# Attention on one core: products of exponentials and values in two halves, other products at other steps

## The edit

The product with the values is issued in two halves of 256 columns: the first where the whole one stood (i % 4 == 2), the second at the next even step, behind two more units of scores (i % 4 == 0). The first group of each sum of eight stays whole. The helpers of the projections (qk, vp, op) take parts; both parts are issued at the same step, so vp and op are as before, and qk becomes two matmuls of 256 columns. Other work moves to other steps, on PE and on the engine that reads it:

| work | step before | step after |
|---|---|---|
| copy of the sums: ovc(b-1, 1), ovc(b, 0) | 2, 34 | 4, 36 |
| transposes ho(b-1, 1), ho(b, 0) | 8, 40 | 6, 46 |
| otk(b-1, 1), otk(b, 0) on DVE | 8, 40 | 6, 46 |
| transposes ot, copy otr | 12 | 10 |
| layer norm's statistics on DVE | 18 | 16 |
| maxima's transposes mxt(b, 1), mxt(b+1, 0) | 22, 54 | 20, 52 |
| projections qk 0, qk 1 | 28, 36 | 28, 32 |
| projection v | 44 | 46 |
| transposes for the router, features | 40 (last batch 34) | 32 (34) |
| router's product, route | 48 (last batch 38) | 62 (38) |

The output projection op (16) and zt (4) stay. The diff, cut to its core:

```diff
@@ act, the loop @@
+                        if b and i == 4:
+                            ovc(b - 1, 1)
                         if b + 2 < NB and i == 4:
                             ht(b + 2)
-                            if i == 2:
-                                ovc(b - 1, 1)
...
-                        if i == 34:
+                        if i == 36:
                             ovc(b, 0)
@@ pe @@
-                def qk(b, i):
+                def qk(b, i, parts=(0, 1)):
...
-                    e.matmul(PS[:, o, :], Ws[i][:], hT[:], start=True, stop=True).then_inc(*k.inc("qk_mm", b, i))
+                    for c in parts:
+                        m = e.matmul(PS[:, o, 256 * c:256 * c + 256], Ws[i][:], hT[:, 256 * c:256 * c + 256], start=True, stop=True)
+                    if 1 in parts:
+                        m.then_inc(*k.inc("qk_mm", b, i))
...
-                def pv(m):
+                def pv(m, c):
                     b, g, kt = m // 16, m // 4 % 4, m % 4
                     k.wait_ge("oz")
                     k.wait_ge("v_ok", b)
                     k.wait_ge("exp", 4 * m + 3)
                     if m and m % 8 == 0:
                         k.wait_ge("ov", m // 8 - 1)
+                    n = slice(256 * c, 256 * c + 256) if m % 8 else slice(0, 512)
                     for j in range(4):
-                        p = e.matmul(PS[32 * j:32 * j + 18, PVB, :], pair_rows(b, g, j, kt), E[:, m % 4, j, :],
-                                     start=(m % 8 == 0), stop=(m % 8 == 7))
-                    p.then_inc(*k.inc("pv_mm", m))
+                        p = e.matmul(PS[32 * j:32 * j + 18, PVB, n], pair_rows(b, g, j, kt), E[:, m % 4, j, n],
+                                     start=(m % 8 == 0), stop=(m % 8 == 7 and c == 1))
+                    if c or m % 8 == 0:
+                        p.then_inc(*k.inc("pv_mm", m))
...
                         expu(n + 1)
                         if i % 4 == 2 and n > 2:
-                            pv(n // 4 - 1)
+                            pv(n // 4 - 1, 0)
+                        if i % 4 == 0 and n > 4 and (n // 4 - 2) % 8:
+                            pv(n // 4 - 2, 1)
                         if b + 2 < NB and i == 4:
                             zt(b + 2)
-                        if b:
-                            if i == 8:
-                                ho(b - 1, 1)
-                            if i == 12:
-                                ot(b - 1)
-                            if i == 16:
-                                op(b - 1)
-                        if i == 22:
+                        if b and i == 6:
+                            ho(b - 1, 1)
+                        if b and i == 10:
+                            ot(b - 1)
+                        if b and i == 16:
+                            op(b - 1, (0,))
+                        if b and i == 16:
+                            op(b - 1, (1,))
+                        if i == 20:
                             mxt(b, 1)
...
-                pv(16 * NB - 1)
+                pv(16 * NB - 2, 1)
+                pv(16 * NB - 1, 0)
+                pv(16 * NB - 1, 1)
```

More of the change, by code:

```diff
@@ L859, in act @@
                         exp(64 * b + i + 1)
+                        if b and i == 4:
+                            ovc(b - 1, 1)
                         if b + 2 < NB and i == 4:
                             ht(b + 2)
-                        if b:
-                            if i == 2:
-                                ovc(b - 1, 1)
-                            if i == 12:
-                                otr(b - 1)
-                        if i == 22:
-                            rows(b, 1)
[L869 to L873, removed]
-                        if i == 34:
+                        if b and i == 10:
+                            otr(b - 1)
+                        if i == 20:
+                            rows(b, 1)
+                        if b + 2 < NB and i == 28:
+                            qk(b + 2, 0)
+                        if b + 2 < NB and i == 32:
+                            qk(b + 2, 1)
+                        if b + 2 < NB and i == 46:
+                            v(b + 2)
+                        if i == 36:
                             ovc(b, 0)
-                        if b and i == (40 if b < NB - 1 else 34):
+                        if b and i == (32 if b < NB - 1 else 34):
                             features(b - 1)
-                        if b and i == (48 if b < NB - 1 else 38):
+                        if b and i == (62 if b < NB - 1 else 38):
                             logits(b - 1)
+                        if b + 1 < NB and i == 52:
+                            rows(b + 1, 0)
                         if b in (4, 6) and i == 38:
@@ L883, in act @@
                             act_exp(e, k, 2)
-                        if b + 1 < NB and i == 54:
-                            rows(b + 1, 0)
                 ovc(NB - 1, 1)
@@ L951, in dve @@
                             mxr(n // 2)
-                        if b:
-                            if i == 8:
-                                otk(b - 1, 1)
-                            if i == 16:
[L956 to L960, removed]
+                        if b and i == 6:
+                            otk(b - 1, 1)
+                        if b and i == 16:
+                            xo(b - 1)
+                        if b and i == 16:
+                            k.wait_ge("x_a", b - 1)
+                            dve_bn(e, k, "f", b - 1)
+                        if i == 46:
                             otk(b, 0)
@@ L1022, in zt, with vp @@
                     transposes(bank_a(("hT", b)), Z[:].rearrange("p t n -> p (t n)")).then_inc(*k.inc("zt_mm", b))
-                def qk(b, i):
+                def qk(b, i, parts=(0, 1)):
                     k.wait_ge("weff")
                     k.wait_ge("hT", b)
-                    o = bank_a(("qf", b, i))
-                    e.matmul(PS[:, o, :], Ws[i][:], hT[:], start=True, stop=True).then_inc(*k.inc("qk_mm", b, i))
-                def vp(b):
-                    o = bank_a(("v_ok", b))
-                    for t in range(4):
+                    if 0 in parts:
+                        bank_a(("qf", b, i))
+                    o = bank["qf", b, i]
+                    for c in parts:
+                        m = e.matmul(PS[:, o, 256 * c:256 * c + 256], Ws[i][:], hT[:, 256 * c:256 * c + 256], start=True, stop=True)
+                    if 1 in parts:
+                        m.then_inc(*k.inc("qk_mm", b, i))
+                def vp(b, parts=(0, 1)):
+                    if 0 in parts:
+                        bank_a(("v_ok", b))
+                    o = bank["v_ok", b]
+                    for t in range(2 * parts[0], 2 * parts[-1] + 2):
                         m = e.matmul(PS[:, o, t * P:(t + 1) * P], hT[:, t * P:(t + 1) * P], Wv[:], start=True, stop=True)
-                    m.then_inc(*k.inc("v_mm", b))
+                    if 1 in parts:
+                        m.then_inc(*k.inc("v_mm", b))
                 def mxt(b, hf):
@@ L1106, in ot, with op @@
                     transposes(bank_a(("oT", b)), otok[:].rearrange("p t n -> p (t n)")).then_inc(*k.inc("ot_mm", b))
-                def op(b):
+                def op(b, parts=(0, 1)):
                     k.wait_ge("oT", b)
                     k.wait_ge("wog", b)
-                    o = bank_d(("x_a", b))
-                    for t in range(4):
+                    if 0 in parts:
+                        bank_d(("x_a", b))
+                    o = bank["x_a", b]
+                    for t in range(2 * parts[0], 2 * parts[-1] + 2):
                         m = e.matmul(PS[:, o, t * P:(t + 1) * P], oT[:, t * P:(t + 1) * P], WoG[:, b % 2],
                                      start=True, stop=True)
-                    m.then_inc(*k.inc("op_mm", b))
+                    if 1 in parts:
+                        m.then_inc(*k.inc("op_mm", b))
                 k.wait_ge("cs")
@@ L1159, in pe @@
-                        if i == 22:
-                            mxt(b, 1)
[L1161 to L1166, removed]
+                        if b and i == 6:
+                            ho(b - 1, 1)
+                        if b and i == 10:
+                            ot(b - 1)
@@ new lines, in pe @@
+                        if b and i == 16:
+                            op(b - 1, (0,))
+                        if b and i == 16:
+                            op(b - 1, (1,))
+                        if i == 20:
+                            mxt(b, 1)
+                        if b + 2 < NB and i == 28:
+                            qk(b + 2, 0, (0,))
+                        if b + 2 < NB and i == 28:
+                            qk(b + 2, 0, (1,))
+                        if b + 2 < NB and i == 32:
+                            qk(b + 2, 1, (0,))
@@ L1167, in pe @@
+                        if b + 2 < NB and i == 32:
```

(18 more changed lines are left out.)

## What the kernel has to compute

```python
h = _layernorm(x) * (1 + ca) + sa
Q = _lora_linear(h, Wq, bq, Aq, Bq).reshape(8, 512, 16, 8)      # K and V alike
energy = jnp.einsum('nqhd,nkhd->nhqk', Q, K) / jnp.sqrt(8.0)
attn = jax.nn.softmax(energy, axis=-1)
out = jnp.einsum('nhqk,nkhd->nqhd', attn, V).reshape(8, 512, 128)
x = x + ga * _lora_linear(out, Wo, bo, Ao, Bo)
h = _layernorm(x) * (1 + cb) + sb
logits = jnp.einsum('btd,ed->bte', h, w_router)
```

## Baseline

| | before |
|---|---|
| median of 3 runs | 971.08 us |
| profiled execution: its time / its span | 971.25 us / 969.4 us |
| PE busy | 825.5 us (85%) |
| DVE busy | 746.9 us (77%) |
| ACT busy | 614.3 us (63%) |
| chain that ended last: PE / DVE / POOL | 44% / 21% / 13% |
| mean granted clock | 0.915 |

### One profiled run, no edit

How to read it: one execution, slowest core, us unless ns; L and a number is a source line. 1 busy time by engine, 2 the same in 40 slices (tenths; PEclk the granted TensorE clock), 3 DMA queues, 4 the chain that set the end, 5 groups by cost and what they waited for, 6 DMA issues and landing times.

```text
span 969.4 us, 14044 instructions
## 1 busy us (share of the span) xinstructions
PE 825.5 (85%) x4566; PEld 438.3 (45%) x4566; DVE 746.9 (77%) x1560; ACT 614.3 (63%) x1097; POOL 477.8 (49%) x783
## 2 busy tenths in 40 slices
PE   5499999999988988797896999899962937899996
PEld 4232223323312222222374777787751525676664
DVE  6598888888899878882277688878839776999971
ACT  1128888888867867576385677667733754576541
POOL 4702564737366666346364067775658308314221
PEclk9659999999999999899599899999987957899998
DMA  6834736475647374202104166666533100000001
GB/s 200 189 85 154 177 122 167 131 157 146 142 124 166 112 179 112 86 24 106 62 29 170 35 242 213 232 220 205 189 120 145 26 8 1 0 1 1 1 34 54
DMA packets 45076, 110.77 MB, mean 114 GB/s; under 512 B 7806, under 2 KB 20606, under 8 KB 39494
## 3 DMA queue, kind: packets, MB, share of 16 engines
q1 hardware_dynamic: 39436, 98.33, 34.6%
q0 software_dynamic: 4992, 10.36, 3.1%
q10 hardware_dynamic: 576, 1.19, 0.4%
HBM read 57.65 MB, written 51.03 MB: 112 GB/s over the span
## 4 chain that ended last, share of the span: by engine, by line
PE 44%; DVE 21%; POOL 13%; issue 11%; ACT 6%; DMA 3%; SPq 1%; POOLq 0%; ACTq 0%; DVEq 0%
PE PS L1073 11%; POOL yd L1278 9%; PE PS L1062 8%; PE PS L1046 6%; DVE mx L896 5%; DVE cb L2334 3%; PE PS L1028 1%; PE PS L319 1%; PE PS L1083 1%; PE PS L320 1%; PE PS L321 1%; PE PS L2429 1%; PE PS L1017 1%; POOL Gl L1270 1%; ACT E L808 1%
## 5 line engine op out<-in xcount | busy, mean ns | idle before, releaser
L896 DVE TENSOR_REDUCE mx<-PS 128x2 f32<-128x1024 f32 x256 | 305.5, 1220 | 60.4 <-PE PS L1046 58.5
L808 ACT ACTIVATE E<-PS 128x512 f32<-128x512 f32 x512 | 272.4, 597 | 70.7 <-PE PS L1062 66.5
L1062 PE MATMUL PS<-Q,K 51*128 51x512 bf16 x512 | 167.6, 399 | 15.4 <-ACT E L808 7.3
L1046 PE MATMUL PS<-K,Q 48*128 48x512 bf16 x512 | 144.2, 413 | 27.2 <-DVE mx L896 15.7
L1073 PE MATMUL PS<-E,V 128*18 128x512 f32 x1024 | 142.1, 629 | 0.0
L1062 PEld LDWEIGHTS PS<-Q,K 51*128 51x128 bf16 x512 | 37.5, 95 | 175.9 <-ACT E L808 98.8
L1278 POOL DMA_INDIRECT yd<-yt,goes x92 | 96.1, 1045 | 42.3 <-issue 23.7
L1442 DVE TENSOR_TENSOR Gl<-Gf,Gh 128x512 fp32r<-128x512 f32 x117 | 84.7, 739 | 25.7 <-ACT Gh L1313 21.4
L510 POOL DMA_INDIRECT xs<-HT,pos x64 | 64.0, 1001 | 72.6 <-ACT E L808 41.3
L1307 ACT ACTIVATE Gf<-PS,WR 128x512 f32<-128x512 f32 x92 | 63.3, 689 | 42.1 <-PE PS L321 30.4
L2334 DVE SCALAR_TENSOR_TENSOR cb<-ye,gt,cb 128x128 f32<-128x128 f32 x224 | 62.4, 356 | 0.0
(11 more groups left out here) (421 smaller groups left out, 1830.6 us busy)
## 6 DMA issues: line engine op xcount, KB each, us to landing
WR<-wsd SPq DMA_DIRECT2D x23, 1028.0 KB
xs<-zero SPq DMA_DIRECT2D x8, 2112.0 KB, 7.2
wsd<-wsp SPq DMA_DIRECT2D x8, 1024.0 KB, 4.1
Q<-dqk SPq DMA_DIRECT2D x16, 384.0 KB
K<-dqk SPq DMA_DIRECT2D x16, 384.0 KB
HT<-xs SPq DMA_DIRECT2D x23, 264.0 KB
dqk<-SPL SPq DMA_DIRECT2D x31, 192.0 KB, 2.8
stage<-in_w SPq DMA_DIRECT2D x9, 516.0 KB
```

Source lines behind the costliest of these rows:

```text
L808: e.activation(E[:, m % 4, n % 4], PS[:, bank["exp", n], :], ACT.Exp).then_inc(*k.inc("exp", n))
L896: e.tensor_reduce(mx[:, 2 * s % 96:2 * s % 96 + 2], PS[:, o:o + 2, :], AX.X, ALU.max, negate=True).then_inc(*k.inc("max", s))
L1046: return e.matmul(PS[:, o + n % 2, :], Q[r, b % 3, h // 2, qt * P:(qt + 1) * P], K[r, b % 3, h // 2, :], start=True, stop=True)
L1062: e.matmul(PS[:, o, :], K[r, b % 3, h // 2, kt * P:(kt + 1) * P], Q[r, b % 3, h // 2, :], start=True, stop=True).then_inc(*k.inc("exp_mm", n))
```

## Timing with the edit

The edit saved 1.4% of the run time.

The changed kernel takes 957.95 us (median of 4 runs, 955.9 to 959.03), the kernel before 970.56 us beside it (4 runs). The ratio is 0.9856, with a 95% interval of 0.9827 to 0.9884. Ratios here leave out runs that are over 1.5% above the shortest of their kernel (five of the ten with the new steps alone, three of the ten with the last batch whole), so they need not be the quotient of the medians.

What follows compares the result with a forecast made beforehand. It took DVE's maxima reductions to bound plain attention periods (2.38 us) and PE those with projections (3.12 us). Per batch, 1.5 us exposed less 2 recovered gave -0.5; over 8 batches about -4 us, to 967 us, range 948 to 985.

Steps and rivals of the forecast that it cites:

- the sum: Attention loop: 1.5 us exposed less 2 us recovered, -0.5 us per batch, 8 batches, about -4 us.
- The cost of the halves: PE, attention loop: 0.1 us fill per block, 0.1 us on the next matmul; at most 2.8 us per batch, 1.5 exposed.
- what sets the plain period: Attention periods with nothing inserted: DVE sets their 2.38 us by two maxima reductions of 1.19 us.
- Net per steady batch: Attention loop: 1.5 us of added PE time less 2 us of recovered ACT wait, -0.5 us per batch.
- The term that was too small: ACT's wait for scores, 6.7 us per batch: halves of about 0.55 us should recover some 2 us.
- the clumps: Work gathered at steps 32 and 46 of the attention loop: gives back part of the recovered wait, no size given.

Runs made afterwards that it cites:

- the new steps alone: The changed kernel with the product whole at its old step and the copy of its sums at the old steps: 969.42 us against 971.57, ratio 0.9914.

## Review

### Why the prediction was right in direction and range, and short in size

It said 967 us, a range of 948 to 985, and faster as the likeliest. The time is 957.95: the direction and the range hold, but the gain is 12.6 us where 4 were forecast. The range was 37 us wide, its lower end came from no sum, and two places where most of the gain arose were not in the sum. So that the range holds is in part luck.

**Main cause.** The product of exponentials and values was one PE block of 0.98 us between scores. ScalarE has three PSUM banks of scores and empties one in 0.5 us, so in plain stretches (where no other product is inserted) it ran dry behind every such block and waited 0.31 to 0.34 us per four exponentials, and PE in turn waited for a bank. In two halves of 0.56 us, with scores between them, that wait is gone: four units take 2.20 instead of 2.38 us beside the maxima, and 1.98 instead of 2.38 us in the last batch, where none are left beside them. With the halves alone, and every other step as before, the kernel took 965.05 us against 971.57 (ratio 0.993, interval 0.9905 to 0.9955). With both halves at one place, so that nothing runs between them, it took 971.97 us against 971.57 (ratio 1.0014): the spacing does it, not the shorter matmuls. This is about half of the gain. The other half came with the new steps of the other work.

**The cost of the halves was nearly right.** About 0.1 us of fill per block and 0.1 us on the first scores behind it, at most 2.8 us of PE per batch, was the forecast. In PE's chain a half takes 0.56 us, so two take 0.14 us more than a whole one of 0.98, and one more first score takes 0.32 instead of 0.22 us: 0.24 us for each of 14 products, 3.4 us per batch. The Trainium skill, "TensorEngine Tiling (Array Packing)", section "Key Properties", says that a change of the tiling mode drains TensorE; the product uses four column tiles and the scores don't, and the trace agrees: each passage shows 0.32 us for scores that take 0.22 us among themselves.

**The step that failed: what sets the plain period.** The prediction had it that two reductions of 1.19 us on VectorE set the 2.38 us, so that a plain period could not fall. It fell to 2.20 us in the changed kernel. The 2.38 us were PE's own chain with a wait for ScalarE's bank in it (0.98 + 0.32 + 0.22 + 0.22 + 0.24 + 0.39 us). The 1.19 us were VectorE's busy time divided by the count, and that mean mixes reductions that stand alone, 1.22 us from start to end, with ones that start before the one ahead has ended. Back to back they start 1.13 to 1.14 us apart, in both kernels. So two need about 2.27 us, and periods of 2.20 us can't go on for long: the stretch of them in the trace lasts 4.4 us, from 196.3 to 200.7.

**Net per steady batch.** Forecast -0.5 us, measured -0.99 (46.81 to 45.82): -0.74 by the halves alone (46.07), the rest by the steps. The term that was too small is the wait of ScalarE that is won back: 2 us were forecast, and its wait for scores fell by 3.2 us, from 5.4 to 2.2. Against that its waits for the other products rose by 3.0 us, from 1.7 to 4.7. The same new steps with whole products made the batch 47.60 us, 0.8 worse. So inserted work in clumps costs time beside blocks of 0.98 us and not beside blocks of 0.56 us; the prediction spoke of the clumps, but gave them no number.

**The step that was missing: the last batch.** The sum took all 8 batches as alike. The last one runs maxima beside its first 18 units only, so behind them ScalarE sets the pace, and in its middle the engines wait for the routing, and the clock goes down there to 0.50, the lower of its two levels (1.2 and 2.4 GHz). It went from 52.17 to 44.88 us; less 1 us of shift between the copies it is counted by, that is nearly half of the gain in this pair of traces. Other traces put it lower: with spaced halves in the last batch it took 46.89, 47.73 and 49.49 us, without them 51.64, 51.64 and 53.72 us. So the mean gain is about 5 us, and one trace can be off by half of it. Halving the product in that batch alone, with all else as before, gave a ratio of 0.9949 (interval 0.9922 to 0.9975), 5 us of 976.54. Making the product whole again in the last batch of the changed kernel lengthened that batch to 51.64 us in the trace, but the kernel's ratio stayed at 0.9853 (interval 0.9821 to 0.9885), so the times don't confirm the share in that direction. Two things add up: at full clock four units take 1.98 instead of 2.38 us, and at the low clock 3.05 instead of 3.67; and the stretch at the low clock is shorter. Before, the granted clock was 0.50 from 457 to 474 us; after, from 444 to 447 us, and then 1.00 until the exponentials end.

**The other step that was missing: batches 4 to 6.** From the halves alone (ratio 0.993) to the whole change (0.9856) there are 7 us, and the steady batches hold about 1 of them. The traces place the rest. From the copy of the transposed hidden state in batch 4 to the copy of batch 6's sums, the four kernels with the old steps took these times:

| old steps | us |
|---|---|
| kernel before | 165.1 |
| halves alone | 169.8 |
| both halves at one place | 168.7 |
| halves in the last batch alone | 171.2 |

The four with the new steps:

| new steps | us |
|---|---|
| changed kernel | 164.5 |
| products whole | 162.6 |
| last batch whole | 160.0 |
| first half's output transposes back at step 40 | 159.9 |

The means are 168.7 and 161.7 us, 7 us apart, and the two sets don't overlap, whether the product is whole or halved in them. The second copy stands two units, about 1 us, later in four of these kernels, which doesn't change that. So the new steps very likely save time there, and the halves don't. In the pair of the result the difference is only 0.6 us, and the last batch holds more of the gain instead: how the two share it changes from run to run.

**What stays open.** Why the new steps help in batches 4 to 6, and which of them does, isn't known. It isn't the first half's output transposes: with these back at their old step the ratio was 0.9823, and the stretch took 159.9 us. The other moves weren't taken apart. The same instructions took 165.1 and 171.2 us there in two traces of old steps, and 164.5 and 160.0 us in two of new ones. In both pairs the longer time goes with more time at a clock of 0.50 (17.1 and 30.7 us, 27.3 and 10.2 us). So the size of 7 us, from four traces against four, is rough.

### What to carry to other kernels

When two engines are coupled by a ring of few buffers, compare the longest block on the producer with what the ring holds: here three banks at 0.5 us each stood against 0.98 us of other work plus the time to refill, and each plain period lost 0.3 us of ScalarE though PE was shown at 98% busy. Split the block and put the consumer's work between the parts; splitting it in place does nothing. Cost the last pass of a pipelined loop by itself, as the work that ran ahead is missing there and another engine sets the pace. Two engines with the same number per period are no proof of which one limits: follow the chain to the matmul that waits, and take an engine's least time per piece from starts that follow each other without a wait (1.13 us here), not from its busy time divided by the count (1.19 us).

### What the runs showed of the hardware

Halved matmuls cost nothing by themselves: sixteen of 256 columns took 0.99 us from the block's start to the next scores (180.50 to 181.49 us), and eight of 512 took 0.98. The cost comes with each passage between the product and the scores, about 0.07 us on the block and 0.1 us on the first scores behind it.

The stays at the low clock in the last batch were shorter with spaced halves. The clock fell to 0.50 in this batch in every trace: in some when PE stood still for 3 to 4 us waiting for the routing (before, the halves alone, both halves at one place), in others soon behind the router's product, without such a gap, and in two of these (halves in the last batch alone, first half's transposes at step 40) once more behind such a gap. In the four traces whose last batch has whole products, or both halves in one place, PE waits 0.26 us for ScalarE in each period of 3.67 us. The clock stayed at 0.50 for 17.1, 17.1 and 23.9 us and, with the new steps alone, from 447.9 us to behind the end of the batch. In the four with spaced halves PE runs without such gaps at the low clock, and the longest stay was 3.4 us in two of them and 10.2 us in the other two. In three of them the clock was back at 1.00 while exponentials were left; in the one with step 40 it came back with the last products. The Trainium skill, "TensorE: Matmul & The Clock Gate", Part 1, says that the default state is the throttled one and that activity releases it; the shorter stays where PE has no gaps agree with that. Which feature of the stream did it wasn't isolated.
